# Four-head scores and value products spread between value tiles in a perceiver block on eight cores

### Which function is being tuned?

```python
x = x + xattn(layernorm(x), ctx)      # 16 heads of 32; ctx: 16 x 1601 x 512, keys and values projected from it
x = x + attn(layernorm(x))            # 64 rows per batch
x = x + ffn(layernorm(x))             # down(silu(gate(q8(h))) * up(q8(h))), weights rounded to -1, 0, 1

# xattn, per batch:
query, key, value = split(q @ w_q.T + b_q), split(ctx @ w_k.T + b_k), split(ctx @ w_v.T + b_v)
scores = einsum('bhqd,bhkd->bhqk', query, key) / sqrt(32)
scores = where(mask == 0, -1e9, scores)
x = einsum('bhqk,bhkd->bhqd', softmax(scores), value)
```

### Which lines change?

Scores of a quarter of the keys are now issued for all four head rows at once (four pieces per phase instead of eight), so the next piece waits for all four caps of the last. The value products loop over chunks outside and groups inside, and are issued a few chunks at a time between fills: "weigh" for the first half of the heads, "late" for the second. The lists are laid out anew: phases (1, 0) and (1, 1) begin a fill sooner, the split of the value weights moves from ahead of the phases into (0, 0), and the centring of the output projection's weights and of the residual moves from behind the last phase into (1, 1).

```diff
-SCORE_HEADS = ((0, 1), (2, 3))
+HEADS = 4
-XO_BANKS, ... = (4, 7), ...
+XO_BANKS, ... = (2, 7), ...
 PHASES = {
...
-    (1, 1): [("scores", 0), ("fill", 46), ("total", 1), ("scores", 1), ("fill", 47), ("mean", 1), ("scores", 2), ("fill", 48),
-             ("scores", 3), ("fill", 49), ("scores", 4), ("fill", 50), ("scores", 5), ("fill", 51), ("scores", 6), ("exp", 0),
-             ("fill", 52), ("scores", 7), ("exp", 1), ("exp", 2), ("fill", 53), ("turn", 0), ("exp", 3), ("ternary", 0),
-             ("fill", 54), ("turn", 1), ("ternary", 1), ("fill", 55), ("turn", 2), ("ternary", 2), ("fill", 56), ("turn", 3),
-             ("fill", 57)],
+    (1, 1): [("total", 1), ("scores", 0), ("fill", 45), ("mean", 1), ("scores", 1), ("fill", 46), ("scores", 2), ("fill", 47),
+             ("scores", 3), ("exp", 0), ("fill", 48), ("exp", 1), ("fill", 49), ("turn", 0), ("exp", 2), ("ternary", 0),
+             ("fill", 50), ("turn", 1), ("exp", 3), ("weigh", (0, 4)), ("fill", 51), ("turn", 2), ("fill", 52), ("turn", 3),
+             ("ternary", 1), ("fill", 53), ("weigh", (4, 7)), ("ternary", 2), ("fill", 54), ("late", (0, 4)), ("ternary", 3),
+             ("fill", 55), ("weigh", (7, 10)), ("late", (4, 5)), ("ternary", 4), ("centre", 0), ("fill", 56), ("late", (5, 9)), ("fill", 57),
+             ("weigh", (10, 12)), ("late", (9, 12)), ("weigh", (LAST, CH)), ("outputs", 0), ("late", (LAST, CH)),
+             ("outputs", 1)],
 }
...
-        def pe_scores(pe, b, s, n, heads):
+        def pe_scores(pe, b, s, n):
...
-            for i in heads:
+            if n:
+                pe.wait_ge(capped, 16 * ph + 4 * n)
+            for i in range(HEADS):
                 rows = slice(DK * i, DK * i + DK)
-                if n:
-                    pe.wait_ge(capped, 16 * ph + 4 * (n - 1) + i + 1)
...
-        def pe_weigh(pe, b, g):
...
-            for c in range(CH):
-                m = chunk_rows(c)
...
+        def pe_weigh(pe, b, s, c):
...
+            for e, count in emptied_through([AT["v", b, tile_of(c), c]]):
+                pe.wait_ge(emptied[e], count)
+            m = chunk_rows(c)
+            for h in range(HG):
+                dst = weighed_at(b, HG * s + h)
+                shared = (b, s) != (1, 1)
                 for i in range(4):
-                    head, h = P * g + DK * i, g % HG
+                    head = P * (HG * s + h) + DK * i
                     mm = pe.matmul(dst[DK * i:DK * i + DK, :], v_sb[0:m, c, head:head + DK],
-                                   probT[g // HG][i][0:m, c, h * S:(h + 1) * S], start=(c == 0), stop=(c == LAST))
-            mm.then_inc(pv_done, 1)
+                                   probT[s][i][0:m, c, h * S:(h + 1) * S], start=(c == 0 and not (shared and h)),
+                                   stop=(c == LAST), skip_group_check=shared)
+                if c == LAST:
+                    mm.then_inc(pv_done, 1)
...
+        def dve_centre(dve):
+
+            dve.wait_ge(xo_added, 1)
+            dve.tensor_reduce(x_mean[:, 0:1], x_res[:, :], AX.X, ALU.add).then_inc(x_centred, 1)
...
+            dve.wait_ge(aw_loaded["xo"], 16)
+            dve.tensor_reduce(wo_mean[:, 0, :], aw["xo"][:, :, :], AX.X, ALU.add).then_inc(wo_centred, 1)
...
+            for k in range(KC):
+                dve.tensor_scalar(aw["xo"][:, k, :], aw["xo"][:, k, :], wo_mean[:, 1, k:k + 1], None,
+                                  ALU.subtract).then_inc(wo_centred, 1)
...
-            dve_low(dve, wv_hi_ready, 1, wv_lo[:, :, :], wv_raw[:, :, :], wv_hi[:, :, :], wv_lo_ready)
             for b in range(B):
                 for s in range(2):
                     dve_phase(dve, b, s)
-            dve.wait_ge(aw_loaded["xo"], 16)
-            dve.tensor_reduce(wo_mean[:, 0, :], aw["xo"][:, :, :], AX.X, ALU.add).then_inc(wo_centred, 1)
...
-            dve_ternary(dve, 0, QUARTERS - 1)
-            for g in range(G):
-                dve_outputs(dve, B - 1, g)
-                if g == 0:
-                    dve_ternary(dve, 1, 0)
...
+            dve_aw_low(dve, "v")
             dve_tail(dve)
...
-            for g in range(G):
-                pe_weigh(pe, B - 1, g)
             pe_tail(pe)
```

More of the change, by code:

```diff
@@ L94 @@
 PV_BANKS, OT_BANKS = (1, 3), (5, 6)
-XO_BANKS, O_BANKS, Q_BANKS, DOWN_BANKS = (4, 7), (4, 7), (7, 5), (4, 6)
+XO_BANKS, O_BANKS, Q_BANKS, DOWN_BANKS = (2, 7), (4, 7), (7, 5), (4, 6)
 ON_ACT, ON_POOL = (1, 3), (2,)
@@ L100 @@
 PHASES = {
[L101 to L114, removed]
@@ L115 @@
-    (1, 1): [("scores", 0), ("fill", 46), ("total", 1), ("scores", 1), ("fill", 47), ("mean", 1), ("scores", 2), ("fill", 48),
-             ("scores", 3), ("fill", 49), ("scores", 4), ("fill", 50), ("scores", 5), ("fill", 51), ("scores", 6), ("exp", 0),
-             ("fill", 52), ("scores", 7), ("exp", 1), ("exp", 2), ("fill", 53), ("turn", 0), ("exp", 3), ("ternary", 0),
-             ("fill", 54), ("turn", 1), ("ternary", 1), ("fill", 55), ("turn", 2), ("ternary", 2), ("fill", 56), ("turn", 3),
-             ("fill", 57)],
-}
+    (0, 0): [("fill", 8), ("scores", 0), ("fill", 9), ("fill", 10), ("gate sum", 1), ("scores", 1), ("fill", 11), ("gate sum", 2),
+             ("scores", 2), ("value low", 0), ("fill", 12), ("gate sum", 3), ("scores", 3), ("exp", 0), ("fill", 13), ("exp", 1),
+             ("fill", 14), ("turn", 0), ("exp", 2), ("fill", 15), ("turn", 1), ("exp", 3), ("fill", 16), ("turn", 2),
+             ("fill", 17), ("turn", 3), ("fill", 18)],
@@ new lines @@
+    (0, 1): [("total", 0), ("scores", 0), ("fill", 19), ("scores", 1), ("fill", 20), ("weigh", (0, 4)), ("fill", 21), ("tile", 0),
+             ("scores", 2), ("fill", 22), ("scores", 3), ("exp", 0), ("fill", 23), ("exp", 1), ("fill", 24), ("turn", 0),
+             ("exp", 2), ("weigh", (4, 7)), ("tile", 1), ("fill", 25), ("turn", 1), ("exp", 3), ("fill", 26), ("turn", 2),
+             ("weigh", (7, 10)), ("fill", 27), ("turn", 3), ("fill", 28), ("tile", 2), ("fill", 29), ("weigh", (10, CH)),
+             ("outputs", 0), ("fill", 30), ("late", (0, 4)), ("tile", 3), ("fill", 31), ("late", (4, 8)), ("fill", 32),
+             ("late", (8, CH)), ("outputs", 1), ("fill", 33)],
@@ new lines @@
+    (1, 0): [("scores", 0), ("fill", 34), ("up sum", 0), ("fill", 35), ("scores", 1), ("mean", 0), ("fill", 36), ("up sum", 1),
+             ("scores", 2), ("fill", 37), ("fill", 38), ("scores", 3), ("up sum", 2), ("exp", 0), ("fill", 39), ("exp", 1),
+             ("fill", 40), ("turn", 0), ("exp", 2), ("fill", 41), ("turn", 1), ("exp", 3), ("fill", 42), ("turn", 2),
+             ("up sum", 3), ("fill", 43), ("turn", 3), ("fill", 44)],
+    (1, 1): [("total", 1), ("scores", 0), ("fill", 45), ("mean", 1), ("scores", 1), ("fill", 46), ("scores", 2), ("fill", 47),
[5 more added lines that the diff above has]
+             ("outputs", 1)],
+}
@@ L123, in chunk_rows, with tile_of @@
+def tile_of(c):
+    return max(j for j in range(TILES) if TILE_C0[j] <= c)
 def chunk_rows(c):
@@ L324, in build @@
         down_done, out_ready, stored = sem("down_done"), sem("out_ready"), sem("stored")
-        total_at = [PS[:, bank, 0:1] for bank in (WB, WB, 0)]
+        total_at = [PS[:, bank, 2 * HG * S:2 * HG * S + 1] for bank in (WB, WB, 0)]
         y_mean_at = PS[:, 2, 0:1]
@@ L410, in pe_turn, with weighed_at @@
             mm.then_inc(turned, 1)
-        def pe_weigh(pe, b, g):
-            if g % HG == 0:
-                halves = 2 * b + g // HG + 1 if b == 0 else 2 * B
+        def weighed_at(b, g):
+            return PS[:, WB, g * S:(g + 1) * S] if (b, g // HG) != (1, 1) else PS[:, g % HG, 0:S]
+        def pe_weigh(pe, b, s, c):
+            if c == 0:
                 for e in ("act", "dve"):
[L419 to L422, removed]
-            for c in range(CH):
-                m = chunk_rows(c)
-                if g == 0 and c >= CH - FILL_BANKS:
-                    for e, count in emptied_through([AT["v", b, TILES - 1, c]]):
-                        pe.wait_ge(emptied[e], count)
+                    pe.wait_ge(laid[e], 4 * (2 * b + s + 1))
+                if (b, s) == (0, 1):
+                    pe.wait_ge(o_taken, HG)
+                elif (b, s) == (1, 0):
+                    pe.wait_ge(wmean_ready, 2)
+            for e, count in emptied_through([AT["v", b, tile_of(c), c]]):
[4 more added lines that the diff above has]
+                shared = (b, s) != (1, 1)
                 for i in range(4):
-                    head, h = P * g + DK * i, g % HG
+                    head = P * (HG * s + h) + DK * i
                     mm = pe.matmul(dst[DK * i:DK * i + DK, :], v_sb[0:m, c, head:head + DK],
-                                   probT[g // HG][i][0:m, c, h * S:(h + 1) * S], start=(c == 0), stop=(c == LAST))
-            mm.then_inc(pv_done, 1)
+                                   probT[s][i][0:m, c, h * S:(h + 1) * S], start=(c == 0 and not (shared and h)),
+                                   stop=(c == LAST), skip_group_check=shared)
```

(49 more changed lines are left out.)

### What does the profiler show before the change?

One profiled execution on the slowest core, in us unless ns is written; L12 is line 12 of the kernel. 1 busy time (PEld: TensorE's weight loads), 2 busy tenths in 40 slices (PEclk: granted clock), 3 DMA queues, 4 the chain that ended last, 5 costly groups with the idle time before them and its releaser, 6 DMA issues.

```text
span 308.5 us, 5746 instructions; the slowest of 8 cores (301.9 to 308.5 us)
## 1 busy us (share of the span) xinstructions
PE 279.5 (91%) x2421; PEld 203.2 (66%) x2421; DVE 181.3 (59%) x360; ACT 139.2 (45%) x180; POOL 53.9 (17%) x44
## 2 busy tenths in 40 slices
PE   6899899999999999899999999999793699885886
PEld 2777766688666689677668966668673587462335
DVE  1474683571255763614537333356959949869994
ACT  3555654883302576202378331166143226553451
POOL 1100100000000000000000002001543571349940
PEclk9599999999999999999999999999798579999699
DMA  6999980003040402066300012008999878860001
GB/s 126 246 304 255 366 295 3 0 3 68 0 128 10 125 16 84 2 185 228 138 0 0 2 32 106 0 0 236 308 342 292 293 193 282 201 247 0 3 0 34
DMA packets 14281, 39.77 MB, mean 129 GB/s; under 512 B 3760, under 2 KB 7600, under 8 KB 10800
## 3 DMA queue, kind: packets, MB, share of 16 engines
q1 hardware_dynamic: 14256, 39.41, 41.6%
HBM read 38.88 MB, written 0.52 MB: 128 GB/s over the span
## 4 chain that ended last, share of the span: by engine, by line
PE 69%; DVE 13%; issue 6%; DMA 5%; SPq 5%; ACT 2%; DVEq 0%
PE PS L341 14%; PE PS L342 12%; PE PS L346 12%; PE PS L393 8%; PE PS L408 7%; DMA mask_raw<-in_mask 5%; PE PS L431 5%; PE PS L475 2%; PE PS L581 2%; PE PS L486 2%; SPq L1091 2%; SPq L1080 1%; DVE aw_k_lo L786 1%; PE PS L597 1%; DVE tern_up L918 1%
## 5 line engine op out<-in xcount | busy, mean ns | idle before, releaser
L1071 POOL TENSOR_SCALAR again<-again,wscale 128x2048 f32<-128x2048 f32 x8 | 17.4, 2170 | 192.0 <-DMA again<-in_w_gate 178.7
L341 PE MATMUL PS<-c_hi,wk_hi 128*128 128x512 f32 (+2 forms) x128 | 47.5, 378 | 3.1 <-ACT c_hi L673 2.2
L809 DVE CUSTOM_DVE_ANT_0 prob<-PS,nmask,nmax 128x402 f32<-128x402 f32 x48 | 28.5, 633 | 28.3 <-PE PS L393 27.7
L342 PE MATMUL PS<-c_hi,wk_lo 128*128 128x512 f32 (+2 forms) x128 | 44.4, 353 | 0.0
L341 PE MATMUL PS<-wv_hi,c_hi 128*128 128x512 f32 (+1 forms) x104 | 44.1, 424 | 0.0
L342 PE MATMUL PS<-wv_hi,c_lo 128*128 128x512 f32 (+1 forms) x104 | 41.4, 398 | 0.0
L341 PEld LDWEIGHTS PS<-c_hi,wk_hi 128*128 128x128 f32 x128 | 25.1, 196 | 16.5 <-issue 7.5
L346 PE MATMUL PS<-c_lo,wk_hi 128*128 128x512 f32 (+2 forms) x128 | 34.4, 351 | 0.0
L615 ACT ACTIVATE v_sb<-PS 128x512 f32<-128x512 f32 (+1 forms) x20 | 12.0, 598 | 47.6 <-PE PS L346 47.5
L346 PE MATMUL PS<-wv_lo,c_hi 128*128 128x512 f32 (+1 forms) x104 | 32.6, 395 | 0.0
L643 ACT ACTIVATE kT<-PS,bk_col 128x512 f32<-128x512 f32 (+2 forms) x24 | 13.7, 579 | 35.3 <-PE PS L346 35.1
(11 more groups left out here) (193 smaller groups left out, 406.4 us busy)
## 6 DMA issues: line engine op xcount, KB each, us to landing
c_raw<-in_ctx SPq DMA_DIRECT2D x8, 512.0 KB, 6.5
gate_in<-in_w_gate SPq DMA_DIRECT2D x4, 1024.0 KB, 20.4
up_in<-in_w_up SPq DMA_DIRECT2D x4, 1024.0 KB, 9.2
again<-in_w_gate SPq DMA_DIRECT2D x4, 1024.0 KB, 9.2
again<-in_w_up SPq DMA_DIRECT2D x4, 1024.0 KB, 10.7
down_in<-in_w_down SPq DMA_DIRECT2D x4, 1024.0 KB, 9.4
c_raw<-in_ctx SPq DMA_DIRECT2D x4, 322.0 KB, 6.4
c_raw<-in_ctx SPq DMA_DIRECT2D x4, 256.0 KB, 4.3
```

Of the source, the lines that this page charges most:

```text
L341: pe.matmul(psum, lh, rh, start=(half == 0 and i == 0), stop=False)
L342: pe.matmul(psum, ll, rh, start=False, stop=False)
L809: dve.tensor_tensor_reduce(prob[s][i][:, keys], PS[:, i, 0:SW], nmask[:, keys], 1.0, nmax[:, i, n - 1:n] if n else BIG, ALU.add, ALU.min, ...
L1071: pool.tensor_scalar(raw, raw, wscale[:, i:i + 1], MAGIC, ALU.mult, ALU.add).then_inc(w_scaled, 1)
```

### How fast was the old version?

| what | before |
|---|---|
| time, median of 3 (range) | 311.52 us (310.81 to 313.0) |
| the profiled execution: its time, span of its slowest core | 310.68 us, 308.5 us |
| busy: TensorE, VectorE, ScalarE, GpSimd | 279.5, 181.3, 139.2, 53.9 us |
| TensorE's waits from 40 to 245 us | 9.4 us at L431 (issue, 3 times), 2.0 us at L408 (on VectorE L667), 1.3 us at L408 (on VectorE L809) |
| one cap, L809 (mean; next one starts after) | 633 ns; 0.57 us |
| granted clock, 178 to 209 / 209 to 229.6 / 229.6 to 247 us | 1.00 / 0.92 / 0.71 |
| VectorE busy in the same stretches | 12.9 of 31.0 / 16.6 of 20.6 / 16.05 of 17.4 us |
| DMA share in the same stretches | 0.09 / 0.98 / 0.86 |

### Did it help?

Change in run time: -5.7%.

| | before | after |
|---|---|---|
| median | 311.16 us (4 runs, 310.69 to 313.0) | 294.18 us (4 runs, 293.46 to 294.65) |
| ratio, 95% interval | | 0.9426 (0.9393 to 0.9459) |
| the profiled execution: time, span of its slowest core | 310.68, 308.5 us | 294.65, 292.4 us |
| last fill ends; output projection starts | 229.7; 246.9 us | 216.7; 218.6 us |
| self-attention's scores start | 264.4 us | 246.6 us |

What follows compares the result with a forecast made beforehand. TensorE, almost never idle from about 40 to 230 us, was taken to bound the kernel. The terms 12 + 11 - 6 - 2 = 15 us faster gave 296.5 us, between 289 and 304.

Steps and rivals of the forecast that it cites:

- value products of the second batch that no longer stand behind the last fill: After the last fill: spread between fills, 4.5 us moves ahead, 1.6 us stays; the projection could start about 11 us sooner.
- gaps that remain: Second batch's value products: 2 us of the 11 us taken off for issue gaps still there.
- The main term: Scores up to the last fill: four heads at a time save about 0.8 us at 15 of 16 places, 12 us.
- the waits cancel: TensorE, about 40 to 230 us: new waits of about 3 us for four caps cancel two of 1.3 and 2.0 us.
- I let 6 us of the 11 be given back: Tail after the last fill: late q weights and centring on VectorE take back 6 us of the 11 us.
- 24.8 us from the last fill to the end of their split: After the last fill: q weights are loaded, then scaled and split on GpSimd, ending at 253.9 us, no longer hidden.
- The way to the other side: VectorE's ordered work and the loads hold TensorE, four-head caps stall every fill: 315 us; slower by over 1% given 0.03.

### Why was the prediction near, and which step of it failed?

The prediction was 296.5 us from 311.5, a gain of 15 us: 12 for scores issued for four heads at a time, a net 3 for value products of the second batch that no longer stand behind the last fill (11 us, less 6 given back and 2 for gaps that remain), and nothing for waits, as new ones would cancel the old. Measured were 294.2 us, a gain of 17. The runs show 13 to 15 us for the scores, nothing clear of noise for the second batch's value products, and the 2 to 4 us that are left in the stream ahead of the last fill. The main term holds; that the sum came within 2.3 us is in part luck, as a term that was too large and two that were too small offset each other.

- **Main cause: scores of heads in different rows of the array run side by side.** The prediction read from two rows that 16 records issued together end in 0.93 us where 8 take 0.91, and made it 0.8 us at each of 15 places. In the kernel before, issuing the two halves of each piece next to each other, with nothing else changed, took it from 311.9 to 298.9 us: 13.0 (10.5 to 15.4) of the 17 us. In the middle of the eight cores the last fill came 13.7 us sooner. A place costs 0.95 us rather than 0.8, as the fill behind it loses another 0.1 us. The Trainium skill, TensorEngine Tiling (Array Packing), section Tiling Modes, lists eight independent tiles for 32 rows by 64 columns; the trace agrees, as the sixteen records of 32 by 64 of four heads take no longer than eight of two.
- **A step that failed: the waits cancel.** The prediction counted 3 us of new waits, four caps (masked copies on VectorE) of 0.57 us under one fill of 2.8 us, against the 3.3 us that went. The trace shows 0.7 us, so this term was too large.
- **The stream up to the last fill gained more than the scores.** With the second batch's value products alone put back behind it, the changed kernel's last fill ends at 211.0 us instead of 229.7 (in the middle of the eight cores 210.0 instead of 226.9), and its time is 4.3 us under that of the kernel in which only the scores were moved together. TensorE's waits from 40 us to the last fill fell from 4.7 to 1.5 us on the slowest core and from 4.4 to 1.5 us on the middle one: two ahead of turns (the transposes of the weights of attention), 3.3 us, and an issue gap of 1.4 us in the first batch's products went, 0.8 and 0.7 us came. A stretch at a lower clock went too: behind the wait of 2.0 us at 219.5 the transposes took 2.67 us, and 1.58 us elsewhere (granted clock 0.68 from 218 to 223 us). That these make up the 2 to 4 us is read from the traces; no run isolated them, nor the new order of the lists from the first batch's spread products.
- **The step that failed most: "I let 6 us of the 11 be given back".** All 11 are, as far as the runs resolve it. With the second batch's value products alone moved back behind the last fill, 9.3 us of gaps returned and the projection started 10.7 us later, but the kernel took 294.6 us, as the change itself, and the self-attention's scores started at 247.2 us instead of 246.6. With the centring of the output projection's weights alone moved back it took 294.7 us. The prediction named the place, the weights that are loaded after the last fill, but priced it too low, and saw only the q weights. Its 24.8 us from the last fill to the end of their split (24.3 by the trace) held a wait of ScalarE for the last value product, 5.1 us; with that wait gone the chain still took 23.1 us. Spreading the products also makes the last fill 5.7 us later, and with it the loads of the q, k and output weights, behind which the down weights queue. TensorE then waits 7.6 us for rows that ScalarE copies only after the q weights, runs the next products at a granted clock of 0.51, which costs 2.4 us, and the norm's root waits for a sum over down weights that land 18.3 us after their issue.
- **Not one chain but several end together.** Taking ScalarE's two waits in the tail away left the time at 293.7 us. Loading the q weights before the last fill, in the place of the v weights, brought the scores to 237.1 us and left the time at 294.4, as the store of the v rows then took 11.3 us. 2 MB less of down weights on top gave 293.0 us, as ScalarE's sums now held the exponentials. Queuing the output weights behind that store instead made 297.2 us, as the last down quarter came later. With the q and v weights exchanged, spreading the value products paid, 294.4 against 297.1 us, but the first is no faster than the 294.2 us without the exchange, and the second no faster than 294.6. From the reciprocal root of the last norm to the end all but one of these kernels take 27 us, so only what brings that root forward counts. Which set of changes would is left open; no kernel that loads all its weights got under 293.7 us.

The way to the other side that the prediction named, caps that stall every fill and a blocked VectorE for 315 us, did not appear.

### What carries over to other kernels?

Look for two groups of the same small product, on different rows of the array, that happen to stand next to each other: if they end together in the time of one, every separated pair is worth a full group, and the start of what follows it. A gap on the busiest engine is worth its length only if what follows doesn't wait for something else: here 9 us of gaps went, but moving the products ahead of the last fill made the loads that this fill lets go of 5.7 us later, and TensorE, which then stood 7.6 us, came back at half its clock. Before one wait in a tail is taken away, the times at which its neighbours would end are to be read, for the weights, the root and the trip through DRAM ended within a few microseconds of each other.

### What was not expected of the hardware?

- A small store (256 KB) behind large loads on the same queue took 4.6 us when issued at 243.0, 8.3 us at 238.4 and 11.3 us at 233.4: it landed between 244.7 and 247.6 us each time. In the second and third of these it landed 0.6 us after the last down quarter queued ahead of it, by the start of ScalarE's sum that waits for this quarter (246.11 and 244.11 us); with the output weights queued later and with 2 MB left out it was 0.6 and 0.5 us. Taking away 2 MB queued ahead of it shortened it to 5.3 us, whereas the same 2 MB queued behind the first down quarter did not bring that quarter forward (239.2, then 238.3 and 240.4 us). The Trainium skill, DMA: Bandwidth & Descriptors, section Queues, rings and completion order, says that each DMA engine consumes a ring's descriptors in order; the runs agree for this one queue.
- The issue gaps in the second batch's value products come after 210 and 128 records in the kernel before, 218 and 128 in the run with the products behind; on the slowest cores they last 5.2 to 6.5 and 2.3 to 3.4 us while the loads run (DMA share 0.97 from 232 to 238 us in the kernel before). In the first batch's, with a DMA share of 0.00 from 119 to 123 us, one came after 185 records and lasted 1.4 us. The changed kernel's bursts, of 48 to 80 records between fills and 112 behind the last, had none. What the sequencer waits for there was not tried.
